# Two graph attention layers over a sparse adjacency: layer 1's early sources gathered during the stream for six quads

### What is the reference?

```python
h = relu(layernorm(x))                      # x: 8192 x 64
x = x + elu(softmax(where(adj > 0, leaky(src0[i] + dst0[j]), NEG)) @ Wh0)   # Wh0 = h @ W0.T
h = relu(layernorm(x))
x = x + elu(softmax(where(adj > 0, leaky(src1[i] + dst1[j]), NEG)) @ Wh1)   # Wh1 = h @ W1
# adj: 8192 x 8192 int32, drawn with probability ~ w[i] * w[j] / 4096, w falling with the index:
# row tile 0 (rows 0 to 127) is dense, later ones have a few sources in each row
# leaky(v) = max(v, 0.2 v); a row without sources takes the mean of all rows
```

### What was edited?

Tiles 0 to 15 (2048 rows) are the first four quads. For the tiles of quads 0 to 5, a layer 1 source among these rows is gathered by an "early" job during the stream, once the four quads' rows are stored. Its numerators go to `acc`, its sums and maxima to small tiles. The job of layer 1 behind the stream keeps the other sources and takes the early result as one more column. Key numbers at or above BIG mark such sources in the lists. Layer 0's jobs are all of one quad (16 in place of 14), layer 1's all of two (8 in place of 10), tile 0's pieces are at steps 6 to 16 in place of 10 to 37 with more buffers, the gather buffers are places in one tile, and the mean row is copied in at each score.

```diff
-BUFFERS = 3
-ROOM = (31, 31, 25)
+COLUMNS = 79
+BIG = SKIP
+SPLIT = 6
+INSIDE = 6
+EARLY_SLOTS = (17, 18, 14, 12, 12, 10)
...
-UNITS = (Unit(1, 3, 30, 2, 11, 14, 16, 16), Unit(4, 4, 25, 2, 15, 18, 20, 20), Unit(8, 4, 22, 2, 18, 21, 23, 23),
...
-DENSE_AT = (10, 14, 18, 22, 26, 30, 33, 37)
...
-LAYER_1 = ((8, 9, 22, 12), (4, 6, 30, 16), (6, 8, 26, 14), (9, 10, 20, 12), (10, 12, 20, 12), (12, 14, 18, 10),
-           (2, 3, 22, 12), (1, 2, 25, 14), (0, 1, 30, 16), (3, 4, 24, 12))
+SLOTS_0 = (30, 25, 21, 24, 20, 20, 18, 16, 15, 16, 13, 13, 15, 12, 12, 13)
+UNITS = [Unit(max(1, G4 * q), 3 if q == 0 else 4, SLOTS_0[q], 2 if q < 6 else 1) for q in range(QUADS)]
...
+DENSE_AT = (6, 8, 9, 10, 12, 13, 14, 16)
...
+ORDER = (("layer 0", 0, 12, 16, 18, 18), ("layer 0", 1, 15, 18, 20, 20), ("layer 0", 2, 18, 21, 23, 23),
...
+         ("layer 0", 6, 33, 36, 38, 38), ("layer 0", 7, 36, 39, 40, 40), ("layer 0", 8, 40, 42, 43, 45),
+         ("early", 0, 42, 44, 45, 0), ("layer 0", 9, 44, 46, 47, 49), ("early", 1, 46, 48, 49, 0),
+         ("layer 0", 10, 48, 50, 51, 53), ("early", 2, 50, 52, 53, 0), ("layer 0", 11, 52, 54, 55, 57),
+         ("early", 3, 53, 55, 56, 0), ("layer 0", 12, 55, 57, 58, 60), ("early", 4, 57, 59, 60, 0),
+         ("layer 0", 13, 59, 61, 62, 62), ("early", 5, 61, 63, 64, 0), ("layer 0", 14, 63, 65, 66, 66),
+         ("layer 0", 15, 67, 68, 69, 70)) + tuple(("early", q, 0, 0, 0, 0) for q in range(INSIDE, SPLIT))
...
+LAYER_1 = ((1, 23, 12), (0, 28, 14), (3, 24, 14), (2, 15, 8), (4, 22, 12), (7, 17, 10), (5, 19, 10), (6, 18, 10))
...
             def some_slots(j, first, last):
...
+                    slot = idx_early[:, EARLY_AT[q] + k:EARLY_AT[q] + k + 1] if job.early else idx[job.list % 3][:, k:k + 1]
                     pool.indirect_dma_start(
-                        out=G[b][:, (k + 1) * ROW:(k + 2) * ROW], out_offset=None, in_=tabs[JOBS[j].layer],
+                        out=G[:, (at + k) * ROW:(at + k + 1) * ROW], out_offset=None,
+                        in_=tabs[1][0:SPAN, :] if job.early else tabs[job.layer],
...
+            def take_early(j):
+                job = JOBS[j]
+                act.wait_ge(summed, CHUNKS_TO[j + 1])
+                act.activation(acc[:, cols(job.first, F, job.n)], psS[1][:, 0:job.n * F], ACT.Copy).then_inc(early_taken, 1)
...
             def score(j):
...
+                if job.mean:
+                    dve.tensor_copy(G[:, at:at + ROW], mean_row[:, :])
+                    dve.drain()
...
+                if job.merged:
+                    dve.tensor_copy(every[:, :, s:w], early_max[:, job.first:job.first + n].rearrange("p (c a) -> p c a", a=1))
...
             def weigh(j, at):
...
+                if hi > s:
+                    t0 = job.first + h * G4
+                    done = dve.tensor_tensor(to[:, s - lo], by_tile(acc[:, cols(t0, F, n)], n),
+                                             w[:, h * G4:h * G4 + n, s:s + 1].broadcast_to([P, n, F]), ALU.mult)
```

More of the change, by code:

```diff
@@ L42 @@
 QUADS = TILES // G4
-BUFFERS = 3
-ROOM = (31, 31, 25)
+COLUMNS = 79
[3 more added lines that the diff above has]
+EARLY_SLOTS = (17, 18, 14, 12, 12, 10)
+EARLY_AT = [sum(EARLY_SLOTS[:k]) for k in range(SPLIT + 1)]
+EARLY_QUADS = PART // P // G4
 @dataclass(frozen=True)
@@ L77, with layer, early, mean @@
     always: int
-    unit: int
-    kept: tuple
+    list: int
+    quads: tuple
+    scored: int = 0
+    weighed: int = 0
+    summed: int = 0
+    scaled: int = 0
+    @property
+    def layer(self):
+        return 0 if self.kind == "layer 0" else 1
+    @property
+    def early(self):
+        return self.kind == "early"
+    @property
+    def mean(self):
+        return 0 if self.early else 1
+    @property
+    def merged(self):
+        return self.kind == "layer 1" and self.quads[0] < SPLIT
     @property
     def width(self):
-        return self.slots + 1
+        return self.slots + self.mean
+    @property
+    def columns(self):
+        return self.width + self.merged
+    @property
+    def gate(self):
+        return self.scored + 2
 @dataclass(frozen=True)
@@ L94 @@
     copied: int
-UNITS = (Unit(1, 3, 30, 2, 11, 14, 16, 16), Unit(4, 4, 25, 2, 15, 18, 20, 20), Unit(8, 4, 22, 2, 18, 21, 23, 23),
[L101 to L105, removed]
+SLOTS_0 = (30, 25, 21, 24, 20, 20, 18, 16, 15, 16, 13, 13, 15, 12, 12, 13)
+UNITS = [Unit(max(1, G4 * q), 3 if q == 0 else 4, SLOTS_0[q], 2 if q < 6 else 1) for q in range(QUADS)]
+ALWAYS_0 = (16, 14, 12, 12, 10, 10, 10, 8, 8, 8, 6, 6, 6, 6, 6, 6)
+KEPT = [sum(u.slots for u in UNITS[:k]) for k in range(QUADS + 1)]
 STEPS = 80
@@ L130 @@
[L130 to L133, removed]
+DENSE_AT = (6, 8, 9, 10, 12, 13, 14, 16)
+DENSE_LOAD = ((4, 3), (6, 3), (7, 3), (8, 3), (10, 3), (12, 1), (13, 1), (15, 3))
+DENSE_ROWS = (0, 1, 2, 3, 0, 1, 2, 0)
+JOINED = 18
+ORDER = (("layer 0", 0, 12, 16, 18, 18), ("layer 0", 1, 15, 18, 20, 20), ("layer 0", 2, 18, 21, 23, 23),
+         ("layer 0", 3, 20, 23, 25, 25), ("layer 0", 4, 25, 28, 30, 30), ("layer 0", 5, 29, 32, 34, 34),
+         ("layer 0", 6, 33, 36, 38, 38), ("layer 0", 7, 36, 39, 40, 40), ("layer 0", 8, 40, 42, 43, 45),
[4 more added lines that the diff above has]
+         ("layer 0", 15, 67, 68, 69, 70)) + tuple(("early", q, 0, 0, 0, 0) for q in range(INSIDE, SPLIT))
@@ new lines @@
+STAGES = ((1, 23, 25, 27), (0, 25, 27, 29), (2, 26, 29, 31), (3, 28, 31, 33), (4, 33, 35, 37), (5, 37, 39, 41), (6, 41, 43, 45),
+          (7, 43, 45, 47), (8, 47, 48, 51), (9, 51, 52, 55), (10, 55, 56, 59), (11, 59, 60, 62), (12, 61, 63, 65),
+          (13, 64, 65, 66), (14, 70, 71, 73), (15, 72, 73, 75))
+SCALED = {q: scaled if q else JOINED + 4 for kind, q, _, _, _, scaled in ORDER if kind == "layer 0"}
+TAILS = [Tail(q, SCALED[q], *stages) for q, *stages in STAGES]
+POW_AFTER = {4: (0,), 5: (1, 2), 6: (3,), 7: (4,), 8: (5,), 10: (6,), 11: (7,), 13: (8,), 15: (9,), 17: (10,), 19: (11,),
+             20: (12,), 21: (13, 14, 15)}
@@ new lines @@
+JOBS = [Job(kind, UNITS[q].first, UNITS[q].n, EARLY_SLOTS[q], EARLY_SLOTS[q], -1, (q,), *steps) if kind == "early" else
+        Job(kind, UNITS[q].first, UNITS[q].n, UNITS[q].slots, ALWAYS_0[q], q, (q,), *steps) for kind, q, *steps in ORDER]
+ONES = len(JOBS)
+IN_STREAM = [j for j, job in enumerate(JOBS) if job.scored]
+BEHIND = [j for j, job in enumerate(JOBS) if not job.scored]
+LAYER_1 = ((1, 23, 12), (0, 28, 14), (3, 24, 14), (2, 15, 8), (4, 22, 12), (7, 17, 10), (5, 19, 10), (6, 18, 10))
@@ new lines, with place @@
+for k, (o, slots, always) in enumerate(LAYER_1):
+    pair = (UNITS[2 * o], UNITS[2 * o + 1])
+    JOBS.append(Job("layer 1", pair[0].first, pair[0].n + pair[1].n, slots, always, QUADS + k, (2 * o, 2 * o + 1)))
+LISTS = QUADS + len(LAYER_1)
+LISTED = {job.list: j for j, job in enumerate(JOBS) if not job.early}
+BUFFERS = 4
+NARROW = 8
+PLACES = ((0, 31, 57), (0, 18, 36, 54), (0, 24, 53))
+def place(j):
+    at = PLACES[0][j % 3] if j < NARROW else PLACES[1][(j - NARROW) % 4] if j < ONES else PLACES[2][(j - ONES) % 3]
+    return at, at + JOBS[j].width
@@ L136, in halves, with lies_on @@
+def lies_on(j):
+    lo, hi = place(j)
+    return max((i for i in range(j) if place(i)[0] < hi and lo < place(i)[1]), default=-1)
+assert all(place(j)[1] <= COLUMNS for j in range(len(JOBS)))
 def halves(n):
@@ L143, in chunks_of @@
         most = CHUNK // (n * F)
-        count = max(4 if j == len(JOBS) - 1 else 2, -(-job.width // most))
-        size = -(-job.width // count)
-        out += [(h, n, s, min(s + size, job.width)) for s in range(0, job.width, size)]
+        count = max(4 if j == len(JOBS) - 1 else 2, -(-job.columns // most))
+        size = -(-job.columns // count)
+        out += [(h, n, s, min(s + size, job.columns)) for s in range(0, job.columns, size)]
     return out
@@ L185, in build @@
         wh = sb("wh", [P, TILES * ROW])
-        G = [sb(f"G{b}", [P, ROOM[b] * ROW]) for b in range(BUFFERS)]
+        G = sb("G", [P, COLUMNS * ROW])
+        mean_row = sb("mean_row", [P, ROW])
         planes_sb = sb("planes", [P, PLANES * P], BF16)
@@ L227, in build @@
         length = [sb(f"length{b}", [P, 1]) for b in range(2)]
[L228 to L231, removed]
+        counts = sb("counts", [1, LISTS], I32)
+        idx = [sb(f"idx{b}", [P, SLOTS], U32) for b in range(3)]
+        pens = [sb(f"pens{b}", [P, MOST * SLOTS]) for b in range(3)]
+        raw = sb("raw", [P, 8 * -(-SLOTS // 8)])
+        plain = sb("plain", [P, SLOTS])
+        late = sb("late", [P, SLOTS])
+        late_pens = sb("late_pens", [P, max(EARLY_SLOTS)])
+        idx_early = sb("idx_early", [P, EARLY_AT[-1]], U32)
+        pens_early = sb("pens_early", [P, G4 * EARLY_AT[-1]])
+        early_max = sb("early_max", [P, TILES])
+        early_sums = sb("early_sums", [P, TILES])
+        over = sb("over", [P, 3 * LISTS + SPLIT])
         over_all = sb("over_all", [P, 1])
         flag = sb("flag", [1, 1], I32)
-        z = sb("z", [P, MOST * (SLOTS + 1)])
```

(145 more changed lines are left out.)

261 lines of the change are left out of this document (131 added, 130 removed).

### What does the profiler show before the change?

How to read it: one execution, slowest core, us unless ns; L and a number is a source line. 1 busy time by engine, 2 the same in 40 slices (tenths; PEclk the granted TensorE clock), 3 DMA queues, 4 the chain that set the end, 5 groups by cost and what they waited for, 6 DMA issues and landing times.

```text
span 1131.1 us, 12987 instructions
## 1 busy us (share of the span) xinstructions
PE 771.7 (68%) x3664; PEld 554.1 (49%) x3664; DVE 650.5 (58%) x1847; ACT 566.6 (50%) x422; POOL 534.7 (47%) x493
## 2 busy tenths in 40 slices
PE   2656666857886777686787686846375966887644
PEld 1532223735664555363463464535264855766543
DVE  7342453867677463553465356565677677768335
ACT  5667676867867877868849768600211011000000
POOL 9207636154165230061052423540777776577770
PEclk9995556969788889787888899867567978888977
DMA  9999999999999999999989999600810101111010
GB/s 323 317 264 402 401 407 400 417 402 409 415 405 406 411 406 417 418 370 405 416 331 383 396 403 414 266 16 12 302 30 15 22 13 21 21 26 33 13 16 10
DMA packets 89291, 298.41 MB, mean 264 GB/s; under 512 B 48110, under 2 KB 50752, under 8 KB 56960
## 3 DMA queue, kind: packets, MB, share of 16 engines
q1 hardware_dynamic: 74528, 289.65, 66.6%
q0 software_dynamic: 14048, 7.84, 3.6%
q10 hardware_dynamic: 640, 0.07, 0.1%
HBM read 298.02 MB, written 6.51 MB: 269 GB/s over the span
## 4 chain that ended last, share of the span: by engine, by line
DMA 36%; PE 23%; DVE 10%; issue 10%; ACT 9%; POOL 7%; DVEq 2%; POOLq 1%; SPq 1%; ACTq 0%
DMA arena<-in_adj 35%; PE psS L822 16%; ACT arena L567 9%; POOL G L503 7%; PE psC L759 5%; DVE arena L1115 4%; PE psA L793 1%; PE psW L786 1%; SPq L386 1%; DMA G<-table,idx 1%; DVE kept L999 0%; DVE code L985 0%; POOLq L530 0%; DVE room L1138 0%; DVE arena L1190 0%
## 5 line engine op out<-in xcount | busy, mean ns | idle before, releaser
L503 POOL DMA_INDIRECT G<-table,idx x439 | 485.1, 1105 | 451.0 <-DVE idx L1025 214.9
L567 ACT ACTIVATE arena<-arena,minus_half 128x2048 bf16<-128x2048 int32 x252 | 501.2, 1999 | 153.2 <-DMA arena<-in_adj 143.2
L759 PE MATMUL psC<-arena,planes 128*128 128x342 bf16 x1512 | 319.2, 363 | 159.0 <-ACT arena L567 151.8
L822 PE MATMUL psS<-arena,ident 128*128 128x256 f32 (+1 forms) x1452 | 348.7, 403 | 78.4 <-DVE arena L1115 78.4
L822 PEld LDWEIGHTS psS<-arena,ident 128*128 128x128 f32 x1452 | 295.1, 207 | 127.8 <-issue 73.4
L759 PEld LDWEIGHTS psC<-arena,planes 128*128 128x128 bf16 x1512 | 155.7, 111 | 304.9 <-ACT arena L567 160.2
L1115 DVE TENSOR_TENSOR arena<-G,e 128x704 f32<-128x704 f32 (+10 forms) x276 | 212.2, 837 | 40.5 <-PE psS L822 40.1
L985 DVE MAX8 code<-psC 128x8 f32<-128x342 f32 x63 | 32.8, 520 | 262.1 <-PE psC L759 262.0
L586 ACT ACTIVATE e<-e 128x68 f32<-128x68 f32 (+12 forms) x24 | 7.0, 294 | 243.4 <-DVE e L1100 243.4
L513 POOL TENSOR_TENSOR rstd<-var,power 128x4 f32<-128x4 f32 (+1 forms) x14 | 15.9, 1139 | 115.5 <-DVE var L1164 90.8
L812 PE MATMUL psA<-ident,length 128*1 128x128 f32 x48 | 12.0, 343 | 75.5 <-DVE idx L1025 37.9
(11 more groups left out here) (153 smaller groups left out, 586.5 us busy)
## 6 DMA issues: line engine op xcount, KB each, us to landing
arena<-in_adj SPq DMA_DIRECT2D x252, 1024.0 KB, 13.6
G<-table,idx POOLq DMA_INDIRECT x439, 5.5
acc<-in_adj SPq DMA_DIRECT2D x8, 512.0 KB, 14.3
acc<-scores SPq DMA_DIRECT2D x8, 512.0 KB, 15.4
arena<-in_adj SPq DMA_DIRECT2D x8, 512.0 KB, 11.4
arena<-scores SPq DMA_DIRECT2D x8, 512.0 KB, 12.2
table<-wh SPq DMA_DIRECT2D x4, 528.0 KB, 12.8
table<-wh SPq DMA_DIRECT2D x16, 132.0 KB, 13.2
```

The lines of the kernel that those rows point to most:

```text
L503: pool.indirect_dma_start(out=G[b][:, (k + 1) * ROW:(k + 2) * ROW], out_offset=None, in_=tabs[JOBS[j].layer], in_offset=bass.IndirectOffse ...
L567: act.activation(signs[n % SIGNS][:, 0:PART], ring[n % RING].bitcast(I32), ACT.Sign, bias=minus_half[:, :])\
L759: done = pe.matmul(psC[c][:, 0:WIDTH], planes[part * PER_PART + k], signs[n % SIGNS][:, k * WIDTH:(k + 1) * WIDTH], start=(part == 0 and k ...
L822: done = pe.matmul(psS[h][:, 0:n * F], ident[:, :], prod[nth % 2][:, (k - lo) * n * F:(k - lo + 1) * n * F], start=(k == 0), stop=(k == jo ...
```

### How fast was the old version?

| what | before |
| --- | --- |
| median of 3 runs | 1137.4 us (1137.09 to 1137.57) |
| the profiled execution | 1132.89 us, span 1131.1 us |
| busy: PE, PEld, DVE, ACT, POOL | 771.7, 554.1, 650.5, 566.6, 534.7 us |
| gathers, all | 439, busy 485.1 us |
| DMA queue of the gathers | 3.6% of 16 engines' span |
| granted clock, mean | 0.811 |
| last search of the stream ends | near 734 us |
| layer 1's first gather | near 802 us |

### Faster or slower?

Change in run time: +1.2%.

The changed kernel takes 1151.16 us, median of 4 runs (1149.5 to 1151.97), against 1137.4 us before: a ratio of 1.0119, 95% interval 1.0102 to 1.0137. It is slower by 1.2%, where a gain of 35 us was forecast. The profiled execution has a span of 1146.5 us.

The account below looks back on a forecast made before the run. Transfers bound the stream, then TensorE and VectorE bound layer 1: from 870 us, 141 us of sums, 56 of gaps and 12 of ending reach 1081, against 1131. Less 8 and 7 us, net about 35: 1102 us, range 1080 to 1127.

Parts of the forecast that it names:

- Layer 1's gain: Layer 1 behind the stream: slots cut from 237 to 166, 79 us less of GpSimd, so TensorE and VectorE bind.
- the merging columns: In layer 1: merging columns and longer lists give back some 7 us.
- the forecast's terms: Layer 1 from near 870 us: 152 columns at 0.93, or 141 us; gaps between jobs 56 us; ending 12 us.
- the price of the early work in the stream: In the stream: 83 gathers, by the software queue's 3.6% for 439, take 8 us of all transfer engines.
- The rival: Early jobs and tile 0's pieces, waited for in order, hold stream 2 us in 24 places: 1150 us; chance 0.12.
- a lower clock in layer 1: Part of the way to slower, in layer 1: its clock falls; no separate size, within the 1150 us at chance 0.12.

### Why was the prediction wrong?

The time came out on the side to which 0.12 was given, at 1151 us where 1102 was forecast, in a range from 1080 to 1127. One half of the sum held, the other did not.

**Layer 1's gain was right.** Forecast was that fewer gathers would take GpSimd off the end of the path, and that VectorE's products and TensorE's sums, at 0.93 us a column with 6.5 to 13.6 us between jobs, would set the pace; about 50 us saved, less 7 for the merging columns. Measured from layer 1's first gather to the end: 337.2 us before, 294.9 after, 42.3 us less. The gathers in it fell from 206 to 150. In five runs that changed only work within the stream this part took 293.9 to 295.1 us. The pieces fit too: from the first products of layer 1's second job to the end the forecast had 211 us (870 to 1081), and 214.4 were measured (932.1 to 1146.5), 148 of them in the sums over the 152 columns (0.97 a column) and 67 between the jobs and at the end, where the forecast's terms are 141 and 68 (they add up to 209, not 211).

**The step that failed was the price of the early work in the stream.** It was put at 8 us, the DMA engines' time for 83 more gathers. The time of GpSimd, VectorE and TensorE for the early jobs, and the waits in program order, were put at nothing, as the transfers held the stream and VectorE was busy 49% and GpSimd 30% of that stretch. The stream lost 52 us, measured at the search of its last tile (732.7 us before, 784.5 after), and the join between the stream and layer 1 another 6. Idle shares were read as room. GpSimd's time for a job is not its busy time: gathers follow one another at 1.31 us, not 1.03, and each job ends in a wait of 4.6 to 5.7 us for its last landing (1.34 once), in which the engine is idle and yet not free. With that, a job took 18 to 30 us, where the schedule had one every 21 us, and eleven of them, six early and five of layer 0, took 252.5 us, where the 22 tiles beside them had taken 231 us before. Even then GpSimd's busy share from 500 to 700 us was only 62% (123.81 of 200 us).

**The main cause is GpSimd's time between 490 and 745 us, passed on in program order.** VectorE waits for a job's rows at the score, with the next search behind it; TensorE waits at the sum, with the next encoding behind it; then ScalarE's signs stop, and then the transfers (their share was 0.02 from 695 to 700 us, after TensorE had sat idle for 18.6 us). With 65 of the 83 early gathers left out the last search came at 755.0 us in place of 784.5, 29.5 of the 52 us, and the kernel took 1118.6 us. With all the work kept and only five gathers of the next job issued ahead of each landing wait, GpSimd's eleven jobs took 225 us, the last search came at 758.3 us and the kernel took 1124.3 us, 0.9885 of the time before the change. That one edit turns the change from a loss of 1.2% into a gain of 1.1%. The load of the added gathers on the DMA engines is not what was taken away in these 26 us (784.5 to 758.3): all the gathers are in that run, and the queue that carries them took 3.4% of the engines' span after the change and 3.6% before. Nor is TensorE's lower clock in the stream (0.80 from 500 to 700 us, 0.87 before): with the early jobs moved behind the stream it was 0.78 there, and the stream ended on time.

**A second cause is where the sums stand.** With those 65 gathers left out VectorE waited for no row, and TensorE still waited 52 us for VectorE's products, up to 11.8 us at a time. Half of the early jobs' products share a step with the making of a list; in that run they began 10.2 us after the end of the search of tile 59 (702.8 to 713.0 us), behind a score, layer 0's finish and the list, and their sums come near the start of the next step. With the sums alone moved one step on, the kernel took 1137.6 us and the last search came 11 us earlier (773.6); with the 65 gathers left out besides, 1108.9 us and 746.1 us. Some 13 us of delay are left then, nearly all of it from tile 60 on, and their cause is open. The amount of the early products may make up part of it, as leaving out 71 of the 83 early rows from the products and sums, with all gathers kept, brought the last search 9 us earlier; no run took all three away.

**The rest of the change by itself is free in the stream.** With the six early jobs behind the stream the last search came at 733.2 us, 732.7 before the change, though the search had been 23 us late at tile 17, soon after tile 0's pieces: the transfers caught up. That kernel took 1216.4 us: as jobs of their own, the early gathers pay only within the stream.

**The rival came true in size, and in part in mechanism.** It named waits in program order, 2 us in each of some 24 places, and 1150 us. There were fewer and longer: TensorE's 11 waits for products came to 75.6 us where 7 had been 27.6. The other half of it, a lower clock in layer 1, did not happen: from the first products of layer 1's second job to the end the granted clock was 0.83 in both kernels. That its 1150 us lie so near the 1151 measured is in part luck. It was given 0.12, because the forecast priced busy time and never laid one job's whole cycle beside its share of the steps.

### What carries over to other kernels?

Before work is put into another stage's idle time, take one round of it on each engine as that engine's program runs it, waits for landings included, and compare it with the time that the stage leaves for a round; here GpSimd, at a busy share of 62%, was full. Where one engine issues gathers and waits for each batch to land, issue part of the next batch before the wait. In programs that run in order, a late result blocks whatever stands behind its wait, so place the consumer a step later when the producer's step is long, and look at what it guards.

### What did the runs show of the hardware?

A gather landed later beside a full stream than beside quiet DMA engines. GpSimd's wait after its last gather of a job, in the kernel after, under the stream and in a pause of it:

```profile
685.82 1.01 POOL L584 DMA_INDIRECT G<-table,idx_early  x1 [5.61 <-DMA G<-table,idx]
...
702.89 1.03 POOL L594 TENSOR_TENSOR rstd<-var,power 128x4 f32<-128x4 f32 x1 [1.34 <-DMA G<-table,idx_early]
```

Stretches around these two waits (columns as above: the last three are granted clock, DMA share, GB/s):

```profile
679.00:685.00 6.00, 0.00 (x0) 0.00 (x0) 0.00 (x0) 0.85 (x1) 1.01 (x1) 0.87 1.02 404
701.00:703.00 2.00, 2.00 (x15) 1.47 (x14) 0.00 (x0) 1.05 (x2) 0.66 (x2) 1.00 0.01 0
```

5.61 us beside a DMA share of 1.02, and 1.34 us beside 0.01. With the early jobs behind the stream there were five such waits between them: 5.29 us beside a share of 1.02, then 2.38 us beside 0.02, and 2.03, 2.00 and 1.99 us beside 0.01. The Trainium skill, "DMA: Bandwidth & Descriptors", section "Anatomy of one DMA — SWDGE (gpsimd) path", gives a fixed cost of about 2.0 us for each DMA issued from GpSimd, most of it the receipt of the last write. These waits count from the end of the instruction that issues the gather. So counted, the trace agrees beside quiet DMA engines, by 1.99 to 2.38 us, and 1.34 us in the pause above; beside the stream the measurement differs, and decides: 4.61 to 5.67 us in nine of the ten waits between 490 and 745 us that ended with a landing. What makes it longer there, no run here separates.
